# A four-layer graph network kernel: the order of scores, exponentials and turns at the border between its second layer and its attention

**Profiler page.** The page is one execution under the profiler, slowest core; times in us unless marked ns, Lnnn a source line. Parts: engine busy times, 40 slices in busy tenths (PEclk is TensorE's granted clock), DMA queues, the critical chain, the costliest instruction groups (busy, mean ns, idle before and its releaser), DMA issues.

```text
span 1788.6 us, 40361 instructions
## 1 busy us (share of the span) xinstructions
PE 1740.1 (97%) x15000; PEld 1132.7 (63%) x15000; DVE 1228.7 (69%) x2405; ACT 975.9 (55%) x1505; POOL 896.7 (50%) x849
## 2 busy tenths in 40 slices
PE   7999999999998899999999999999999999999996
PEld 3444444444444677877877877778778777644442
DVE  4777775222124889999999999999999999301322
ACT  0110111010011898999999999999999999411101
POOL 0211111111113755778878789788787886540211
PEclk9999999999998999999999999999999999999998
DMA  9867666799997645444545455454454553797991
GB/s 371 313 223 253 253 250 240 266 322 399 377 384 227 221 140 165 157 158 153 164 146 165 144 162 163 165 163 154 149 180 141 161 166 115 309 371 273 327 325 61
DMA packets 138637, 396.92 MB, mean 222 GB/s; under 512 B 16224, under 2 KB 66656, under 8 KB 113888
## 3 DMA queue, kind: packets, MB, share of 16 engines
q1 hardware_dynamic: 117504, 356.83, 56.8%
q10 hardware_dynamic: 18720, 30.42, 4.7%
q0 software_dynamic: 2240, 7.34, 1.4%
HBM read 333.19 MB, written 61.34 MB: 221 GB/s over the span
## 4 chain that ended last, share of the span: by engine, by line
PE 90%; DVE 3%; DMA 3%; issue 1%; ACT 1%; POOL 1%; ACTq 0%; SPq 0%; DVEq 0%; POOLq 0%
PE bank L577 34%; PE bank L726 23%; PE bank L747 14%; PE bank L685 13%; DMA q_dram<-arena 2%; DVE arena L1259 1%; PE bank L565 1%; PE bank L598 1%; PE bank L599 1%; PE bank L638 1%; PE bank L592 0%; PE bank L753 0%; PE bank L635 0%; PE bank L615 0%; PE bank L773 0%
## 5 line engine op out<-in xcount | busy, mean ns | idle before, releaser
L959 ACT ACTIVATE arena<-arena,small 128x2048 f32<-128x2048 f32 x256 | 516.3, 2017 | 6.9 <-DVE small L1259 6.9
L726 PE MATMUL bank<-ident,arena 128*128 128x128 f32 x3592 | 485.8, 278 | 3.0 <-ACT arena L971 2.1
L726 PEld LDWEIGHTS bank<-ident,arena 128*128 128x128 f32 x3592 | 398.0, 141 | 86.6 <-issue 40.7
L577 PE MATMUL bank<-arena,stat_s 128*128 128x512 f32 x1008 | 439.4, 593 | 4.3 <-DVE arena L1226 2.2
L971 ACT ACTIVATE arena<-bank 128x512 f32<-128x512 f32 x673 | 377.5, 605 | 64.2 <-PE bank L726 64.1
L685 PE MATMUL bank<-k,parts 128*128 128x512 f32 x1024 | 353.0, 434 | 13.0 <-DVE small L1259 10.3
L577 PEld LDWEIGHTS bank<-arena,stat_s 128*128 128x128 f32 x1008 | 189.2, 190 | 229.4 <-issue 228.0
L747 PE MATMUL bank<-arena,stat_x 128*32 128x128 f32 x8192 | 276.5, 276 | 0.0
L747 PEld LDWEIGHTS bank<-arena,stat_x 128*32 128x32 f32 x8192 | 208.1, 109 | 90.8 <-issue 81.9
L577 PE MATMUL bank<-arena,stat_x 128*128 128x512 f32 x512 | 231.0, 604 | 10.1 <-DMA arena<-adj_cols 7.8
L685 PEld LDWEIGHTS bank<-k,parts 128*128 128x128 f32 x1024 | 158.3, 191 | 31.2 <-DVE small L1259 24.3
(11 more groups left out here) (155 smaller groups left out, 1436.9 us busy)
## 6 DMA issues: line engine op xcount, KB each, us to landing
arena<-adj_cols SPq DMA_DIRECT2D x190, 1024.0 KB, 6.5
stat_s<-adj SPq DMA_DIRECT2D x85, 512.0 KB, 4.8
group_dram<-stat_s SPq DMA_DIRECT2D x63, 512.0 KB, 2.8
arena<-group_dram SPq DMA_DIRECT2D x252, 128.0 KB, 2.8
arena<-adj SPq DMA_DIRECT2D x43, 512.0 KB, 4.7
parts<-q_dram SPq DMA_DIRECT2D x128, 64.0 KB, 2.4
k_dram<-arena ACTq DMA_DIRECT2D x28, 256.0 KB, 7.8
q_dram<-arena ACTq DMA_DIRECT2D x28, 256.0 KB, 13.0
```

The source lines that it names most:

```text
L577: mm_ = pe.matmul(bank[:, to, :], stat[:, jt, :], ring[:, s, j, :], start=(jt == 0), stop=(jt == TILES - 1))
L726: last = pe.transpose(bank[:, b_, h * P:(h + 1) * P], cols[:, st % SETS, h, u * P:(u + 1) * P], ident[:, :])
L959: act.activation(cols[:, s_, h, :], cols[:, s_, h, :], ACT.Exp, bias=shift[:, t % 2, 1, i:i + 1], scale=-1.0, accum_out=blocksum[:, t % 2, ...
```

**Timings so far.**

| what | value |
|---|---|
| time, median of 3 runs | 1792.35 us (1791.59 to 1795.56) |
| the profiled execution's own time | 1790.27 us |
| its span in the trace | 1788.6 us |
| mean granted clock of TensorE | 0.991 |
| TensorE busy | 1740.1 us, 97% |
| VectorE busy | 1228.7 us, 69% |
| ScalarE busy | 975.9 us, 55% |
| GpSimd busy | 896.7 us, 50% |
| TensorE's share of the chain that ended last | 90% |

**Task.**

```python
x = layernorm(x + gru(x, adj))
x = layernorm(x + gcn(x, adj))                     # second layer
# third layer
q, k, v = [(x @ W + b).reshape(n, 4, 32) for W, b in ((Wq, bq), (Wk, bk), (Wv, bv))]
attn = einsum("nhc,mhc->hnm", q, k) / sqrt(32)
neg = where(adj == 0, -inf, attn)
e = where(adj == 0, 0, exp(neg - rowmax(neg)))
out = einsum("hnm,mhc->hnc", e / rowsum(e), v)     # then a gate with x @ Ws + bs
x = layernorm(x + gated(out))
x = layernorm(x + hyperbolic(x, adj))              # fourth layer
```

**Modification.** Scores 4 and 5 and their masks move: score 4 ahead of the last chunk's projections, score 5 between the query's product and the value's (its mask between the two subtractions). Only ten scores stand ahead of the first unit, instead of 13; scores 10 to 21 stand at places of their own among the units 2 to 16, by twos from unit 8 on. Exponentials 4 to 7 of the first tile move from the places 3, 7, 9 and 12 to 10, 11, 13 and 15. One mask conversion on GpSimd moves ahead of a load of keys.

```diff
--- before.py
+++ after.py
@@ -58,6 +58,9 @@
 
 SCORE_LEAD = 13
 EXP_LEAD = 4
+FIRST_LEAD = 10
+FIRST_SCORES = {2: (10,), 4: (11,), 8: (12, 13), 10: (14, 15), 12: (16, 17), 14: (18, 19), 16: (20, 21)}
+FIRST_EXPS = {10: 4, 11: 5, 13: 6, 15: 7}
 BIAS_LEAD = 6
 MASK_AHEAD = 8
 MASKS = 3
@@ -85,6 +88,14 @@
     if i < COLS * H:
         return c, i // H, i % H
     return None if last_chunk else (c + 1, i // H - COLS, i % H)
+
+
+def scores_at(c, k, first, last_chunk):
+
+    if first and k <= max(FIRST_SCORES):
+        return [(0, i // H, i % H) for i in FIRST_SCORES.get(k, ())]
+    ahead = score_ahead(c, k, SCORE_LEAD, last_chunk)
+    return [ahead] if ahead else []
 
 
 def exp_ahead(c, place, last_chunk):
@@ -630,10 +641,12 @@
                 pe.wait_ge(gcn_dve, CV(c, "x2"))
                 turn4(7, x2_new).then_inc(gcn_pe, 1)
 
-            def project(c):
+            def project(c, between=None):
                 pe.wait_ge(gcn_act, CA(c, "x2_t"))
                 pe.matmul(bank[:, 4, :], wk, x2_new_t, start=True, stop=True).then_inc(gcn_pe, 1)
                 pe.matmul(bank[:, 7, :], wq, x2_new_t, start=True, stop=True).then_inc(gcn_pe, 1)
+                if between:
+                    between()
                 for t in range(TPC):
                     last = pe.matmul(bank[:, 5 + t // 2, (t % 2) * 256:(t % 2) * 256 + 256],
                                      x2_new_t[:, t * P:(t + 1) * P], wvs, start=True, stop=True)
@@ -776,9 +789,9 @@
 
             def attention(c, first, last_chunk):
                 for k in range(UPC):
-                    ahead = score_ahead(c, k, SCORE_LEAD, last_chunk)
-                    if k % 2 == 0 and ahead:
-                        scores(*ahead, False)
+                    if k % 2 == 0:
+                        for ahead in scores_at(c, k, first, last_chunk):
+                            scores(*ahead, first and k < UPS)
                     if (k - ATTEND_LAG) % ATTEND_BATCH == 0:
                         for a in range(k - ATTEND_LAG, k - ATTEND_LAG + ATTEND_BATCH):
                             if a >= 0:
@@ -806,8 +819,9 @@
             for i in range(H):
                 scores(0, 0, i, True)
             turn_x2(CHUNKS - 1)
-            project(CHUNKS - 1)
-            for i in range(H, SCORE_LEAD):
+            scores(0, 1, 0, True)
+            project(CHUNKS - 1, lambda: scores(0, 1, 1, True))
+            for i in range(H + 2, FIRST_LEAD):
                 scores(0, i // H, i % H, True)
             pe.wait_ge(gcn_dve, CV(CHUNKS - 1, "root"))
             attention(0, True, False)
@@ -1021,7 +1035,10 @@
                             copy_out(c, k // UPT - 1)
                         elif not first:
                             copy_out(c - 1, TPC - 1)
-                    if k in EXP_PLACES:
+                    if first and k < UPS:
+                        if k in FIRST_EXPS:
+                            exponent(0, FIRST_EXPS[k] // H, FIRST_EXPS[k] % H)
+                    elif k in EXP_PLACES:
                         ahead = exp_ahead(c, EXP_PLACES.index(k), last_chunk)
                         if ahead:
                             exponent(*ahead)
@@ -1217,11 +1234,13 @@
                     dve.wait_ge(gcn_x2_out, 16 * c)
                 normalise(x2_new, y_n).then_inc(gcn_dve, 1)
 
-            def gcn_projections(c):
+            def gcn_projections(c, between=None):
 
                 dve.wait_ge(gcn_act, CA(c, "k_hi"))
                 dve.scalar_tensor_tensor(k_parts[:, 1, :], bank[:, 4, :], bk, k_parts[:, 0, :].bitcast(F32), ALU.add,
                                          ALU.subtract).then_inc(gcn_dve, 1)
+                if between:
+                    between()
                 dve.wait_ge(gcn_act, CA(c, "q_hi"))
                 dve.scalar_tensor_tensor(q_parts[:, 1, :], bank[:, 7, :], bq, q_parts[:, 0, :].bitcast(F32), ALU.add,
                                          ALU.subtract).then_inc(gcn_dve, 1)
@@ -1360,9 +1379,9 @@
                             weigh(c, k // UPT - 1, TURN_BANKS.bank(("out", k // UPT)))
                         elif not first:
                             weigh(c - 1, TPC - 1, TURN_BANKS.bank(("out", 0)))
-                    ahead = score_ahead(c, k, SCORE_LEAD, last_chunk)
-                    if k % 2 == 1 and ahead:
-                        mask(*ahead, first and k < UPC // 2)
+                    if k % 2 == 1:
+                        for ahead in scores_at(c, k - 1, first, last_chunk):
+                            mask(*ahead, first and k < UPC // 2)
                     if k % UPT == ADD_AT:
                         if k >= UPT:
                             add_sets(c, k // UPT - 1, first)
@@ -1387,8 +1406,9 @@
             gcn_norm(CHUNKS - 1)
             for i in range(2, H):
                 mask(0, 0, i, True)
-            gcn_projections(CHUNKS - 1)
-            for i in range(H, SCORE_LEAD):
+            mask(0, 1, 0, True)
+            gcn_projections(CHUNKS - 1, lambda: mask(0, 1, 1, True))
+            for i in range(H + 2, FIRST_LEAD):
                 mask(0, i // H, i % H, True)
             attention(0, True, False)
             for c in range(1, CHUNKS - 1):
@@ -1674,8 +1694,8 @@
             mask_bias(0, 0, True)
             add_bias(CHUNKS - 1)
             gcn_rsqrt(CHUNKS - 1)
+            mask_bias(0, 1, True)
             load_k4(CHUNKS - 2, gcn_k4_sixth_in)
-            mask_bias(0, 1, True)
             pool.wait_ge(gcn_dve, CV(CHUNKS - 1, "root"))
             mask_bias(0, 2, True)
             for m in range(3, BIAS_LEAD):
```

**Effect.** The kernel needs nearly the same time, 0.16% less.

The kernel with the change takes 1787.89 us (median of 13 runs, 1784.49 to 1789.61), the kernel before in the same series 1790.43 us (13 runs). The ratio is 0.9984, 95% interval 0.9976 to 0.9992: faster by 0.16%, with the interval clear of no change. The profiled execution took 1787.36 us with a span of 1785.7 us.

The account below looks back on a forecast made before the run. The prediction took TensorE to bound the kernel after the border, with the second set's first unit deciding. Of 5 us at the first turn it kept 2.2: 1792.35 - 2.2 = 1790.2 us, range 1786.8 to 1793.6.

Parts of the forecast that it names:

- TensorE is the bound behind the border and what counts is the first unit of the second set: Behind the border TensorE is busy 20.00 of 20.00 us (620 to 640 us), so that unit's start decides the time.
- That unit waits for the last of its four exponentials: Second set's first turned unit: its last exponential starts at 603.78 and takes 2.04 us, to 605.8, in the kernel before.
- The first exponential at 576.3 and the first turn 5 us earlier: At the border: ScalarE is free about 576.3, the fourth exponential ends near 585.4, so turns start 5 us earlier.
- The last keys 0.3 us later: At the last chunk's projections: the scores moved among them delay the last keys by perhaps 0.3 us.
- Scores on the last keys reached at 591, first mask there at 593, exponentials of the second set from 594.1: Behind the first turns: ScalarE is free at about 594.1, against 594.96 before; four exponentials with copies took 10.9 us.
- Gain at the first unit of the second set 2.2 us: Of 5 us at the first turn, 1 to 3 us are left at this unit; 2.2 us taken.
- ScalarE's chain of four exponentials sets that unit: Second set's first unit: four exponentials with the copies between them took 10.9 us and end at 604 to 605.
- VectorE's last ten masks: Behind the first score on the last keys: ten masks of 1.27 us each, ending about 2 us earlier.
- The strongest way to the other side: First turns at low clock, last-key scores only at 594, exponentials end at 607.5: 1794.0 us; slower by over 0.2%: 0.12.
- Nothing behind it adds: Behind the second set's first unit: nothing adds to the 1 to 3 us left there.

**Why the prediction was right, and which of its steps missed.**

The measured outcome is a gain of 0.16%, of which the traces put about 1.5 us at the border, the passage from the second layer to the attention. The main cause: in the kernel before, the last keys of the second layer hold TensorE idle (2.77 us of waiting at the first score that reads them). In the kernel after, the first eight turned units are worked off in that time, and the first turn comes 6.7 us earlier, counted, as all that follows, from the last copy of the second layer. The score itself goes out 1.0 us later than before, but the copies of the early units are then mostly off ScalarE's queue: the first exponential of the second set starts 0.9 us behind the end of this score's mask, where it was 2.9 us.

So the four exponentials of the second set start and end 0.8 to 0.9 us earlier, and the first unit of that set goes out 1.8 us earlier. The other 0.9 us come from the new places of scores and exponentials. In the kernel before, the last of the four exponentials ends at 605.82 us, and TensorE, which works through its own scores, turns and products there, comes to the unit at 606.90, 1.1 us later; the same distance is 1.1 to 1.2 us in the three other kernels with thirteen scores ahead. In the kernel after, and in the one with ten scores and own places alone, it is 0.1 us. From the first unit of the second set to the last block weights of the attention 927.6 to 928.2 us pass in six of eight profiled kernels, whatever the order ahead of it. So the 1.8 us go through to the end, less 0.2 to 0.3.

Both parts are needed, as far as the noise allows. With the two scores moved alone the ratio to the kernel before is 1.000 (0.9988 to 1.0012) and the border 1.1 us longer: the first turn still stands behind a score that reads the last keys. With ten scores and own places alone the ratio is 1.0002 (0.999 to 1.0014) and the border 1.6 us longer: turns begin 3.1 us earlier, but the scores on the last keys go out nearly 5 us later. Their intervals overlap that of the whole change (0.9976 to 0.9992) a little at its upper end; the traces point the same way. With the wait for the last keys taken out of the kernel before, the ratio is 0.9985 (0.9971 to 0.9999) and 1.7 us are gained at the border, about what the change gains. Some 0.7 us of these stand already ahead of the first instruction that this edit touches, so what the keys cost at the border is known only as something between 1 and 1.7 us.

Point by point, the kernel after's times brought to the clock of the kernel before by adding 1.34 us:

- TensorE is the bound behind the border and what counts is the first unit of the second set: held, by the 928 us.
- That unit waits for the last of its four exponentials, which ended at 605.8 us: missed for the kernel before, where TensorE's own work brought it there only at 606.9. It holds for the kernel after.
- The first exponential at 576.3 and the first turn 5 us earlier: 576.2 measured, and 6.7 us for the turn. The mask of the seventh score, on which the third exponential waits, started at 577.27 plus 1.34, so 578.6, and not at 580.1: the moved scores were supposed to hold the value product up, but that product took 1.89 us where it took 2.85 before. The 2.85 us are the slow end: in two other kernels with the scores in their old place it took 2.2 and 2.1 us.
- The last keys 0.3 us later: not settled. With the two scores in their old place they land 28.3 to 28.9 us behind the copy in three profiles, with the scores moved 28.3 to 29.7 us in five. In the kernel after it was 29.3 us, 0.1 us ahead of the first score that needs them, so it cost nothing there.
- Scores on the last keys reached at 591, first mask there at 593, exponentials of the second set from 594.1: 590.8, 593.3 and 594.1 measured. The four exponentials and the copies between them take 10.9 us: 10.8 measured, 592.78 to 603.62.
- Gain at the first unit of the second set 2.2 us: 1.8 measured. The forecast's own sum, 594.1 plus 10.9, gives 605.0 in place of 605.8, a gain of 0.8 us, and the exponentials did gain 0.9. The 2.2 us had no term of their own; that the unit gained 1.8 is owed to the 0.9 us that TensorE's order had cost before, which the sum left out. So the size came out near by luck.
- ScalarE's chain of four exponentials sets that unit: only half of it. With these exponentials halved the unit goes out at 43.7 us, against 43.6, because TensorE is held by VectorE's masks ahead of it; only with exponentials and masks both cut does it move, by 2.5 us. The two queues are tied within 0.3 us. The forecast had VectorE's last ten masks end about 2 us earlier; they ended 2.6 us earlier.
- The strongest way to the other side, first turns at the low clock and the scores on the last keys reached only at 594 us: half of it came. The granted clock was 0.68 between 580 and 590 us, but the scores were reached at 590.8.
- "Nothing behind it adds": missed, by little. In the kernel after TensorE waits 0.38 us for units that are turned in blocks by VectorE and make a round through DRAM; with the two scores moved and no wait for the last keys it is 1.08 us, with exponentials and masks cut 1.92 us. This chain isn't driven by the turns. The chain of waits of the kernel after, start and length:

```profile
588.53 7.49 DMA arena<-adj
596.02 0.03 POOLq L1543
596.05 1.09 POOL arena L1544
...
597.15 0.33 SPq L424
...
597.52 5.12 DMA group_dram<-stat_s
...
603.98 3.57 DMA arena<-group_dram
...
607.60 0.64 PE bank L760 x16
```

A tile of the adjacency lands late, GpSimd converts it, only then does the queue of SyncE come to the store of the group, then the store and the load. The units are back 45.7 to 47.4 us behind the last copy of the second layer in seven of the eight profiles, so this chain scatters by more than the 0.38 us by which it bound in the kernel after. A better order of scores and exponentials alone therefore has little left to gain: with the two scores moved and no wait for the last keys the first unit of the second set went out 1.4 us earlier than in the kernel after, and 0.8 us of it reached the end. That this chain is the next limit was shown by the longer waits of 1.08 and 1.92 us, not by a run that shortens it.

The predicted time of 1790.2 us was worked from a base of 1792.35 us, the median of three runs; the longer series had 1790.43 us for the same kernel; 1.9 of the 2.3 us between the predicted and the measured time come from there. In the difference the forecast was 2.2 us, the two medians differ by 2.5 us, the ratio makes 2.9 us (1.4 to 4.3), and the border in the traces 1.5 us. The profiled pair has another 1.34 us ahead of the border, in code that is the same in both; that copy stands anywhere between 559.0 and 564.3 us in the eight profiles. Whether the ratio's surplus over 1.5 us is that scatter or an effect ahead of the border, these runs don't settle.

**What to carry to other kernels.**

Work that is moved into an engine's idle time is paid only as far as the next queue lets it: look for the first instruction that every later one follows at a fixed distance (here the first unit of the second set, with 928 us behind it), and count the gain there, not where the idle time was. Then see what that instruction really waits for: before the change it was TensorE's own order and not the exponentials that it needs. At a border several chains can be tied within a microsecond (here exponentials, masks and, scattering by more than that, a round through DRAM), so halving one of them can show nothing, and the wait has to be sought behind it. When a part of a change gains nothing alone, as both parts here, that doesn't say that it is idle in the whole. Where a gain is this small, compare the same instructions in several profiles first: stretches that no edit had touched differed by 0.7 us here.

**What the runs showed of the hardware.**

With the scores moved the projections ran at a higher granted clock. Windows from 572 to 580 us, of the kernel before and of the kernel after:

```profile
572.00:580.00 8.00, 6.82 (x16) 3.80 (x14) 3.59 (x5) 1.38 (x2) 5.33 (x4) 0.69 1.04 315
572.00:580.00 8.00, 5.64 (x20) 3.44 (x19) 6.82 (x12) 6.44 (x7) 3.12 (x3) 0.93 1.05 296
```

The eight matmuls of the value product took 2.85 and 1.89 us. Over the same eight us behind the copy, 10.5 to 18.5, the mean is 0.69, 0.77 and 0.78 in the three kernels with the scores in their old place and 0.82 to 1.00 in the five with them moved. That the added scores raised the clock isn't shown: in the kernel with the two scores moved alone it was back at 1.00 from 570.41 us, and the first moved score went out at 570.53.

The first turns ran at the low clock in both kernels. In the kernel after the first two units, eight transposes behind an idle time of 1.98 us, take 1.94 us, and in the kernel before 1.91 us; twenty microseconds on, eight transposes take 1.09 us at 1.00. The levels behind these means are 1.2 and 2.4 GHz: in the kernel after the granted clock is 0.50 from 579.5 to 586.3 us, in the kernel before from 590.6 to 594.0 us. In the microseconds ahead of these falls TensorE had gone from wait to wait, the longest 1.89 us in the kernel after and 2.77 us in the kernel before. By the Trainium skill, "TensorE: Matmul & The Clock Gate", section "HAM oscillation — how this bites in real kernels", a TensorE that waits for data between bursts of matmuls is throttled again and runs the next burst cold; these two falls agree with it, and so does the 0.83 of the stretch behind the 1.92 us wait of the kernel with both cuts. So the stretch that was filled from idle time here was not filled at full speed.

The exponential over 1024 columns took 1.15 us against 2.00 us over 2048, and the mask over 512 columns 0.75 us against 1.28 us over 1024: so by an estimate from these pairs about 0.3 and 0.2 us of each don't shrink with the width.
